# Casting twenty-four more expert weight blocks to bf16 in DRAM ahead of their use

### What is the reference?

```python
mod = (silu(c) @ wmod).reshape(4, 6, 1, 2048)
sa, ca, ga, sb, cb, gb = (mod[:, i] for i in range(6))
ga = (2 * (ga >= 0) - 1) * maximum(abs(ga), 0.25)    # gb likewise
h = layernorm(x) * (1 + ca) + sa                     # x: 4 x 2048 x 2048
q, k, v = (einsum('bsd,hed->bhse', h, W) for W in (W_Q, W_K, W_V))
p = softmax(where(causal, -1e9, q @ k.T / sqrt(128)))
x = x + ga * einsum('bhse,hde->bsd', p @ v, W_O)
h = layernorm(x) * (1 + cb) + sb
ew, ei = top_k(h @ gate_w.T, 2); ew = softmax(ew)    # 8 experts
routed = sum over the 2 experts of ew * ((silu(h @ w_gate[e].T) * (h @ w_up[e].T)) @ w_down[e].T)
shared = (silu(h @ sh_gate.T) * (h @ sh_up.T)) @ sh_down.T
x = x + gb * (routed + sigmoid(h @ se_gate_w.T) * shared)
```

### Which lines change?

Expert 0's first six pairs of gate and up blocks and the seventh pair of experts 2 to 7 are cast too, 24 blocks in all. The list of casts grows from 84 to 108. Heads 0 to 11 issue seven each as before, heads 12 to 14 four each, and three are issued after each of the row blocks 5 to 2 of the output projection in GpSimd's program; the casts themselves wait for nothing. The loads of those blocks then read the bf16 copy, and an expert's first load waits for all casts of that expert.

```diff
-NCAST = 6
-CASTS = [(e, hc, w) for e in range(1, NE) for hc in range(NCAST) for w in range(2)]
+
+NCAST = {e: 7 if e >= 2 else 6 for e in range(NE)}
+CASTS = ([(e, hc, w) for e in range(1, NE) for hc in range(6) for w in range(2)]
+         + [(0, hc, w) for hc in range(6) for w in range(2)] + [(e, 6, w) for e in range(2, NE) for w in range(2)])
...
     for h in range(NH):
         if h < 15:
             o.more = woven(h)
+        left = 7 if h < 12 else 4 if h < 15 else 0
...
-            if h < 12 and it[0] == "T" and it[1:] != (0, 0) and (it[1] < 3 or it[2] % 2 == 0):
-                if ncast < len(CASTS):
-                    o.add(("cast", ncast))
-                    ncast += 1
+            if it[0] == "T" and it[1:] != (0, 0) and (it[1] < 3 or it[2] % 2 == 0) and left:
+                o.add(("cast", ncast))
+                ncast += 1
+                left -= 1
...
         steps += [("O", l, dch, 0, NH) for dch in range(4)]
+        if l >= 2:
+            steps += [("cast", 96 + 3 * (5 - l) + i) for i in range(3)]
         steps += [("h2", l + 2), ("ln2", l)]
...
-    d_wb = nc.dram_tensor("wbf", [NE - 1, 12, 128, DC * 128], BF16)
+    d_wb = nc.dram_tensor("wbf", [NE, 14, 128, DC * 128], BF16)
...
-        if e == 0 or hc >= NCAST:
+        if hc >= NCAST[e]:
             return (d_wg, d_wu)[w][e, hc, :, :]
-        return d_wb[e - 1, 2 * hc + w, :, :]
+        return d_wb[e, 2 * hc + w, :, :]
...
-                if u[0] == "gu" and u[1] > 0 and u[2] < NCAST and u[2:] == (0, 0):
-                    g.wait_ge(s_cast[u[1] - 1], 16 * 2 * NCAST)
+                if u[0] == "gu" and u[2:] == (0, 0):
+                    g.wait_ge(s_cast[u[1]], 16 * 2 * NCAST[u[1]])
...
-                    g.dma_start(d_wb[e - 1, 2 * hc + w, :, :], (d_wg, d_wu)[w][e, hc, :, :]).then_inc(s_cast[e - 1], 16)
+                    g.dma_start(d_wb[e, 2 * hc + w, :, :], (d_wg, d_wu)[w][e, hc, :, :]).then_inc(s_cast[e], 16)
```

More of the change, by code:

```diff
@@ L548, in build_nc @@
     s_wv = [[sem(f"s_wv{i}_{k}") for k in range(2)] for i in range(2)]
-    s_cast = [sem(f"s_cast{e}") for e in range(1, NE)]
+    s_cast = [sem(f"s_cast{e}") for e in range(NE)]
     s_wo = [sem(f"s_wo{u}") for u in range(16)]
```

### What does the profiler show before the change?

How to read it: one execution, slowest core, us unless ns; L and a number is a source line. 1 busy time by engine, 2 the same in 40 slices (tenths; PEclk the granted TensorE clock), 3 DMA queues, 4 the chain that set the end, 5 groups by cost and what they waited for, 6 DMA issues and landing times.

```text
span 2097.6 us, 31316 instructions; the slowest of 8 cores (2054.7 to 2097.6 us)
## 1 busy us (share of the span) xinstructions
PE 1860.5 (89%) x11847; PEld 1095.8 (52%) x11971; DVE 759.0 (36%) x1381; ACT 468.5 (22%) x740; POOL 317.3 (15%) x549
## 2 busy tenths in 40 slices
PE   2448899999999999999769999999898898999598
PEld 1224566666666666666434444655554554555243
DVE  3442234444444444444446641111011111110187
ACT  2331222233222223322212330111111011011111
POOL 1110011111111111100100013222121221211121
PEclk9778888899999999999879999999999999999799
DMA  9997388999999999984596496988998999999976
GB/s 213 234 210 120 51 111 119 126 123 137 133 140 131 141 133 139 133 114 70 105 168 212 143 188 124 203 203 227 189 247 223 190 248 213 209 242 189 237 267 254
DMA packets 85336, 359.77 MB, mean 172 GB/s; under 512 B 13952, under 2 KB 14592, under 8 KB 75648
## 3 DMA queue, kind: packets, MB, share of 16 engines
q0 software_dynamic: 66624, 281.35, 77.4%
q1 hardware_dynamic: 18560, 76.34, 10.1%
HBM read 524.93 MB, written 86.64 MB: 292 GB/s over the span
## 4 chain that ended last, share of the span: by engine, by line
PE 70%; DMA 18%; DVE 6%; issue 4%; ACT 2%; POOL 1%; DVEq 0%; SPq 0%; POOLq 0%; ACTq 0%
PE pj L785 11%; PE pj L756 9%; PE sc L928 8%; DMA rD<-wd 7%; PE pj L769 5%; PE sc L892 5%; PE pj L892 5%; PE pj L847 4%; PE pj L958 4%; DMA xl<-ximg 3%; DMA gy<-yd,slots 3%; PE pz L834 3%; PE sc L804 3%; PE pj L741 3%; DMA wo<-wo 2%
## 5 line engine op out<-in xcount | busy, mean ns | idle before, releaser
L928 PE MATMUL sc<-xgT,rD 128*128 128x320 bf16 x2048 | 281.3, 300 | 1.3 <-DVE xgT L1231 1.3
L756 PE MATMUL pj<-hT,rA 128*128 128x512 bf16 x995 | 244.1, 396 | 9.6 <-DVE hT L1266 3.0
L785 PE MATMUL pj<-wv,hT 128*128 128x256 bf16 x2048 | 251.7, 278 | 0.7 <-issue 0.7
L928 PEld LDWEIGHTS sc<-xgT,rD 128*128 128x128 bf16 x2048 | 201.0, 98 | 81.3 <-issue 1.4
L1354 ACT ACTIVATE pb<-sc,negm 128x2048 bf16<-128x2048 f32 (+7 forms) x128 | 155.4, 1218 | 389.0 <-DVE negm L1113 273.7
L1113 DVE TENSOR_REDUCE negm<-sc 128x1 f32<-128x2048 f32 (+7 forms) x128 | 169.2, 1354 | 192.1 <-PE sc L806 191.8
L785 PEld LDWEIGHTS pj<-wv,hT 128*128 128x128 bf16 x2048 | 200.4, 100 | 30.2 <-issue 2.1
L1129 DVE COPY pt<-trf 128x1024 bf16<-128x1024 bf16 (+1 forms) x160 | 102.0, 638 | 188.6 <-PE trf L819 188.5
L756 PEld LDWEIGHTS pj<-hT,rA 128*128 128x128 bf16 x1024 | 101.5, 101 | 130.6 <-issue 43.4
L741 PE MATMUL pj<-rA,silu_rep 128*128 128x512 bf16 x363 | 98.3, 421 | 34.2 <-DMA rA<-wmod 22.1
L769 PE MATMUL pj<-hT,rA 128*128 128x512 bf16 x512 | 127.9, 390 | 0.1
(11 more groups left out here) (145 smaller groups left out, 2107.0 us busy)
## 6 DMA issues: line engine op xcount, KB each, us to landing
rA<-wmod POOLq DMA_DIRECT2D x96, 512.0 KB, 22.5
rD<-wbf POOLq DMA_DIRECT2D x84, 512.0 KB, 17.0
rD<-wd POOLq DMA_DIRECT2D x64, 512.0 KB, 20.3
wbf<-wg POOLq DMA_DIRECT2D x42, 512.0 KB, 28.9
wbf<-wu POOLq DMA_DIRECT2D x42, 512.0 KB, 28.4
xl<-ximg SPq DMA_DIRECT2D x16, 1024.0 KB, 11.5
yd<-yp SPq DMA_DIRECT2D x32, 512.0 KB, 7.4
rD<-wg POOLq DMA_DIRECT2D x22, 512.0 KB, 14.3
```

The source lines that it names most:

```text
L756: mm = t.matmul(ps, wk[:, d * 128:(d + 1) * 128], hT[:, d * 2048 + q * 512:d * 2048 + (q + 1) * 512], start=(d == 0), stop=(d == DC - 1))
L785: mm = t.matmul(ps[:, k * 256:(k + 1) * 256], hT[:, c0:c0 + 128], wvb[g % 2][d // 8][:, (d % 8) * 256:(d % 8 + 1) * 256], start=(d == 0), ...
L928: mm = t.matmul(sc[:, 1024 + w * 512:1024 + w * 512 + CAP], ring2_buf(u)[:, d * 128:(d + 1) * 128], xgT[e % 2][:, d * CAP:(d + 1) * CAP], ...
```

### How fast was the old version?

| what | value |
|---|---|
| median of 3 runs | 2119.82 us |
| profiled execution: time, span of core 0 | 2099.43 us, 2097.6 us |
| PE busy | 1860.5 us (89%) |
| q0, the queue of GpSimd's transfers | 281.35 MB, 77.4% of 16 engines' span |
| PE waits for down weights (rD<-wd) from 930 us on | 14.7 us in 6 waits and 9.4 us in 4 |
| PE waits for shared down weights (rD<-shd) | 17.0 us in 7 waits |
| PE waits for modulation weights from 930 us on | 8.1 us in 2 waits |
| PE waits for output weights (wo) | 3.5 us in 2 waits |
| a bf16 block from the copy (rD<-wbf), issue to landing | 17.0 us (x84) |
| a gate or up block from float32 (rD<-wg, rD<-wu) | 14.3 us (x22 of wg) |
| a cast (wbf<-wg, wbf<-wu) | 28.9 us (x42), 28.4 us (x42) |

### Did it help?

Change in run time: +1.5%.

The changed kernel took 2153.14 us in the median of 4 runs, the kernel before 2122.68 us beside it. The ratio is 1.015, with a 95% interval of 1.0089 to 1.0211: slower by 1.5%, some 32 us. One run of each kernel (2356.94 us after, 2144.64 us before) was disturbed by a slower state of the chip and is left out of the ratio.

The account below looks back on a forecast made before the run. From the second to the sixth expert, weight loading was taken to bound the kernel (transfers about 80 us, TensorE 73). A gain of 20 us less 6 of costs made 14 us: 2105 us, range 2082 to 2130 us.

Parts of the forecast that it names:

- Slower row loads and stores beside them cost some 3 us: Output projection: row loads and stores slow down beside the twelve casts issued there, costing some 3 us.
- a cast as 5 us of all engines: Price of a cast, from the DMA share of about 84 casts between 150 and 930 us: roughly 5 us each.
- room for 46 of 60 us: Output projection, 1100 to 1200 us: 46 us of DMA time are free, and the twelve casts need 60.
- The spill of 15 us to the shared expert's loads: After the projection: some 15 us of casts spill over to shared expert loads, where late blocks have about 30 us slack.
- Casts in heads 12 to 14: Heads 12 to 14: twelve casts need 60 us, over half the DMA share is free; nearly hidden, costing 3 us.
- Gain in the experts: Experts: two cheaper loads save 3 us in each of six periods, 18 us, plus 3 from expert 0; about 20.
- The price of a bf16 block: Expert weight loads: a float32 block takes 3.1 us, a bf16 block half of that, so 1.5 us are saved.
- 42 that are there: Experts: at most 42 us were there to be gained, of which the change was to gain about 20 us.
- the 3 us credited to expert 0's twelve blocks: Expert 0: 18 us less transfer, though it wasn't waiting, may clear the backlog behind the first stall, 3 us more.
- The other side: Projection and shared expert: unthrottled casts delay output weights, x rows, shared weights; 25 us idle, half the gain, 2135 us; no separate chance.

Follow-up runs that it names:

- narrow casts: All 24 casts of the change, but the output projection's twelve each issued as two halves of 1024 columns; 2104.53 us, ratio 0.9961 to the kernel before.

### Why was the prediction wrong?

The forecast was 2105 us, between 2082 and 2130 us, with 5% for slower by over 2%. Measured were 2153 us, a ratio of 1.015 with an interval of 1.0089 to 1.0211: outside the range, and on the other side of no change, though not clearly by over 2%.

**The main cause.** The twelve casts during the output projection kept the rows of x from landing. GpSimd issued all of them within 6 us, right behind the output weights and the shared expert's first four blocks, and they held 77% of the DMA engines until they were done. In that stretch SyncE's queue, which loads the rows that the projection is added to, moved 3.5 MB in 60 us, where the kernel before moved 10.5. A row load took 62 us in place of at most 8, and TensorE stood still for 49 us on every core (47.4 to 51.4). With those twelve casts left out, and expert 0's kept, the wait is 0.4 us and the time that of the kernel before (ratio 1.0023, interval 0.9979 to 1.0067). With six of them the wait is 20.6 us. With the same twelve cut into rows of 2 KB it is 9.2 us, and the ratio 0.9961 (0.9916 to 1.0006). With the twelve whole, but each three held back until their row block was projected, it is 14.1 us, and the ratio 1.0029 (0.9993 to 1.0066).

**The step that failed: "Slower row loads and stores beside them cost some 3 us".** The projection grew by 52.5 us (132.6 to 185.1, mean of the cores), 48.6 of them in the wait for x. The prediction added up DMA work, and that sum was about right: it took a cast as 5 us of all engines (4.6 measured), and found that 1100 to 1200 us has room for 46 of 60 us. But it gave no reason for the 3 us: it asked whether the work fits, and not how long a row load lasts beside the casts. It lasted 62 us, since the casts didn't merely fill the gaps that the rows left. A cast of one contiguous megabyte makes one packet of 32 KB written for each engine, 4.6 us long, where a row's packet writes 8 KB in 0.3 to 0.4 us. Cutting the casts into packets of 2 KB, with the same bytes and the same 4.6 us of all engines for each, raised the rows' share from 19% to 47%; the size of the pieces is thereby shown to matter. The Trainium skill (DMA: Bandwidth & Descriptors, Queues, rings and completion order) has a rule for it: each engine round-robins between queues "at *packet* granularity: it drains a whole packet" before it switches. By that rule long packets take most of the time. The trace agrees in this, but not in one packet each by turns, as it counts packets: three row packets went by for each long cast packet, and about half a row packet for each short one. What the skill calls a packet need not be what the trace counts as one; no run here tells.

**The spill of 15 us to the shared expert's loads** didn't come: the stage from the end of the projection to the first gate/up matmul took 103.6 us before and 103.2 after. The casts had ended at 1179 us, before the stretched projection did.

**Casts in heads 12 to 14, "nearly hidden, 3 us for later modulation and output weights",** holds. With the casts of heads 12 to 14 alone the time did not change measurably, and in the profile TensorE's wait for modulation weights grew by 4.7 us (5.7 to 10.4, mean of the cores) and the stretch from head 12 to the projection by 2.8 us; the wait for output weights went from 2.2 to 3.1 us.

**Gain in the experts, "about 20 us".** The term had the right sign and was too large: from the first gate/up matmul to the last, the experts took 573.0 us where they had taken 583.9, 10.9 us less in the mean of the cores. With narrow casts it is 11.8 us. But the kernel with expert 0's casts alone, whose seventh pairs are as before, took 590.1 us there, so one profile of each kernel leaves some 6 us open. On core 0, whose trace the estimate was read from, it was 14.3 us; core 0 was one of the cores that wait most for down weights (24.1 us, where the mean is 17.2 us, and 9.0 after). On core 1 of the kernel before, an expert followed the other after 74.9 us where core 0 took 79.6, so there was less to win. The price of a bf16 block, half of a float32 one, fits: in stretches of the expert part where only the one or the other sort was pending, packets of 4 KB written took 0.16 and 0.32 us in the median. The "42 that are there" (the waits of the page before add up to 41.1) counted 17 us of waits for shared down weights, and those didn't fall. Of the 3 us credited to expert 0's twelve blocks nothing can be seen.

**The other side was named and given too little.** The prediction's own rival had the unthrottled casts hold up the x rows, at 2135 us. It also said that nothing made the casts wait. What it lacked was how long a row load lasts beside casts with such long packets: it allowed 25 us of idle time where the wait alone was 49.

The profiled pair of runs differs by more (48 us on the slowest core) than the ratio says (32 us; the interval allows 19 to 45); the projection's +52.5 us, the experts' -10.9 and the 4.6 by which the stretch of heads 12 to 15 grew in the kernel after make 46 us. Another 8 us lie before head 12, where the two kernels do the same work.

### What carries over to other kernels?

A free share of the DMA engines can be used by background transfers only if they don't come between the critical ones: ask what each critical transfer will find ahead of it, not only if the sum fits. A transfer that nothing waits for should be gated on the progress of the stage, or cut into small pieces: here rows of 2 KB beside rows of 8 KB, which cost the engines no more (4.6 us a cast). Either took most of the loss away, and neither made the change a clear gain; both together, and other sizes, weren't run. And a load that the engines had not been waiting for (here the first expert's) is no gain when it gets cheaper.

### What did the runs show of the hardware?

- A DRAM to DRAM cast of a contiguous float32 megabyte went as 16 data packets of 32 KB written, and held all 16 engines for 4.6 us; in halves of 1024 columns the packets wrote 2 KB and took 0.29 us, and the whole again 4.6 us.
- With these long packets pending on one queue and 4 to 8 KB packets on another, the second got 19% of the engines over 60 us, and its loads of 1 MB took up to 61.6 us in place of at most 8.2; with 2 KB packets in place of the long ones it got 47%, and they took 16 us.
- With the rows held up, TensorE was busy for 18.1 us of 1150 to 1200 us, and the granted clock fell to 0.63 of 2.4 GHz, the mean of a stretch at both levels; in the next 50 us, busy for 49.6 us, it was back at 1.00.
